# Attention in one layer: PV in two halves of queries, two PSUM banks for its sums, and the division moved from VectorE to GpSimd

**Trace summary.** The page is one execution under the profiler, slowest core; times in us unless marked ns, Lnnn a source line. Parts: engine busy times, 40 slices in busy tenths (PEclk is TensorE's granted clock), DMA queues, the critical chain, the costliest instruction groups (busy, mean ns, idle before and its releaser), DMA issues.

```text
span 527.3 us, 8265 instructions
## 1 busy us (share of the span) xinstructions
PE 512.8 (97%) x3066; PEld 258.3 (49%) x3066; DVE 412.8 (78%) x771; ACT 333.1 (63%) x616; POOL 113.5 (22%) x111
## 2 busy tenths in 40 slices
PE   8999899999999999999999999999999999999997
PEld 4564433333334333333334443334333369898987
DVE  7369789999998899999888999999992039375271
ACT  2341278787887878788777768888788861322140
POOL 3042996000001340000220005660000001650000
PEclk9899899999999999999999999999999999999999
DMA  8268500431403044042204314040000000101011
GB/s 262 68 98 126 188 1 2 62 44 18 61 12 51 1 62 62 1 61 30 33 2 62 44 17 59 3 61 2 1 1 2 0 2 1 40 1 40 1 41 40
DMA packets 12554, 21.90 MB, mean 42 GB/s; under 512 B 2274, under 2 KB 8964, under 8 KB 12036
## 3 DMA queue, kind: packets, MB, share of 16 engines
q1 hardware_dynamic: 11564, 20.14, 22.7%
q10 hardware_dynamic: 952, 1.25, 0.8%
HBM read 6.57 MB, written 2.10 MB: 16 GB/s over the span
## 4 chain that ended last, share of the span: by engine, by line
PE 86%; ACT 4%; SPq 3%; DMA 3%; DVE 2%; issue 1%; ACTq 0%; POOL 0%; POOLq 0%
PE psum L712 23%; PE psum L675 20%; PE psum L683 19%; PE psum L695 12%; SPq L355 3%; PE psum L642 3%; ACT probs L798 3%; PE psum L624 2%; PE psum L611 2%; DVE neg_half L946 1%; PE psum L594 1%; DMA stack<-parts 1%; DMA attn<-in_L_cond_wt_attn 1%; PE psum L544 1%; ACT out_t L843 1%
## 5 line engine op out<-in xcount | busy, mean ns | idle before, releaser
L946 DVE TENSOR_REDUCE neg_half<-psum 128x1 f32<-128x512 f32 x512 | 320.3, 683 | 27.4 <-PE psum L683 22.9
L798 ACT ACTIVATE probs<-psum 128x512 f32<-128x512 f32 x512 | 269.3, 604 | 73.2 <-PE psum L695 72.9
L695 PE MATMUL psum<-stack 49*128 49x512 f32 x512 | 184.2, 451 | 1.6 <-ACT probs L798 0.2
L683 PE MATMUL psum<-stack 48*128 48x512 f32 x512 | 169.1, 438 | 3.3 <-ACT probs L798 3.2
L683 PEld LDWEIGHTS psum<-stack 48*128 48x128 f32 x512 | 78.9, 185 | 135.1 <-ACT probs L798 72.8
L712 PE MATMUL psum<-probs,v_sb 128*17 128x512 f32 x1024 | 134.7, 598 | 0.3 <-ACT probs L798 0.2
L695 PEld LDWEIGHTS psum<-stack 49*128 49x128 f32 x512 | 78.7, 184 | 35.6 <-ACT probs L798 29.3
L806 ACT ACTIVATE hid_full<-psum,cols 128x512 f32<-128x512 f32 x32 | 21.7, 688 | 50.7 <-PE psum L675 50.7
L675 PE MATMUL psum<-w_high,stack 128*128 128x256 f32 x256 | 46.9, 283 | 0.0
L464 POOL CAST parts<-full 128x512 fp32r<-128x512 f32 x12 | 7.3, 610 | 175.3 <-DMA stack<-parts 149.1
L675 PE MATMUL psum<-xn_of,w_high 128*128 128x512 f32 x128 | 41.0, 402 | 0.0
(11 more groups left out here) (87 smaller groups left out, 401.8 us busy)
## 6 DMA issues: line engine op xcount, KB each, us to landing
stack<-parts SPq DMA_DIRECT2D x90, 128.0 KB, 4.5
w_sb<-in_L_cond_w SPq DMA_DIRECT2D x2, 1024.0 KB, 9.3
out_dram<-x_sb SPq DMA_DIRECT2D x8, 256.0 KB, 2.2
x_sb<-in_x SPq DMA_DIRECT2D x3, 512.0 KB, 7.5
stack<-parts SPq DMA_DIRECT2D x9, 64.0 KB, 2.4
x_sb<-in_x ACTq DMA_DIRECT2D x1, 512.0 KB, 3.5
attn<-in_L_cond_wt_attn ACTq DMA_DIRECT2D x1, 512.0 KB, 7.0
attn<-in_L_cond_wt_ffn SPq DMA_DIRECT2D x1, 512.0 KB, 8.2
```

Source lines behind the costliest of these rows:

```text
L683: nc.tensor.matmul(psum[:, bank["M", unit, side, h], :], stack_side(p, h, KS, 0)[:, qc * P:(qc + 1) * P], stack_side(p, h, KS, 1)[:, side ...
L695: nc.tensor.matmul(psum[:, bank["E", step, j], :], stack_side(p, h, KS + 1, 1)[:, kc * P:(kc + 1) * P], queries[:, half, :, :], start=True ...
L798: nc.scalar.activation(probs[:, step % PROBS, j, :], psum[:, bank["E", step, j], :], ACT.Exp, scale=SCALE).then_inc(act_done, 1)
L946: nc.vector.tensor_reduce(neg_half[:, p % 2, side, TB * h + qc:TB * h + qc + 1], psum[:, bank["M", unit, side, h], :], axis=AX_X, op=ALU.m ...
```

**Timings so far.**

- time, median of 3 runs: 530.13 us (527.17 to 531.13)
- profiled execution, its own time: 529.1 us
- its span: 527.3 us
- busy: TensorE, VectorE, ScalarE, GpSimd: 512.8, 412.8, 333.1, 113.5 us
- busy in 170 to 260 us (90 us): TensorE, VectorE, ScalarE, GpSimd: 88.86, 83.25, 71.15, 13.08 us
- busy in 420 to 527 us (107 us): the same: 102.78, 54.59, 32.40, 18.13 us

**Computes.**

```python
xn = modulate(layernorm(x), t_emb @ wt_attn + bt_attn)
q, k, v = (heads(xn @ w + b) for w, b in ((wq, bq), (wk, bk), (wv, bv)))   # 2 x 16 x 1024 x 16
attn = softmax(q @ k.T / sqrt(16))
x = x + (merge(attn @ v) @ wo + bo)
xn = modulate(layernorm(x), t_emb @ wt_ffn + bt_ffn)
out = x + (gelu(xn @ w1 + b1) @ w2 + b2)
```

**Modification.** PV of a step that has no projection, A, O or N piece and isn't the first of its pair is issued as two halves of 256 queries, one in the middle of the step and one at its end; other steps keep one PV of 512. Even and odd pairs sum into two banks, 7 and 6, so that six banks are left for the rest. ScalarE, not VectorE, copies the turned maxima and, for all pairs but the last, the transposed sums, into memory of weights that are no longer needed; GpSimd then makes the reciprocals (a power of -1) and the product. The copy of a pair's sums to out_t stands later in ScalarE's order. There are four buffers for projections in place of three, one projection group begins two steps earlier, two A pieces stand two steps later, and the fill matmuls of the steps ahead of the first PV are placed anew.

```diff
-    FULLS = 3
+    FULLS = 4
...
-    PV_AT, W_AT = 2, 4
+    TURN_AT = 4
...
+        sums_sb = [w[:, :, :].rearrange("p c d -> p (c d)")[:, 0:2 * TB * VW].rearrange("p (t h w) -> p t h w", t=TB, h=2)
+                   for w in (wq_sb, wk_sb)]
+
         psum = ctx.enter_context(nc.psum_tensor("psum", [P, 8, 512], F32))
-        PV_BANK = 7
+
+        PV_BANKS = (7, 6)
...
-        ON_VECTOR = ("turn", "out", "O", "Y")
+        ON_VECTOR = ("O", "Y")
...
-        for p in range(PAIRS):
-            spread(TB * (p + 1) - LEAD, 1, pieces(("turn", p, 0)))
-            if p + 1 < PAIRS:
-                spread(TB * (p + 1), 1, pieces(("out", p, 0)))
+        for p in range(PAIRS - 1):
+            spread(TB * (p + 1), 1, pieces(("out", p, 0)))
+
+        turned_in = {TB * (p + 1) - LEAD: ("turn", p, 0) for p in range(PAIRS)}
         spread(-LEAD, 2, pieces(("Q", 1, 1), ("T", 2, 0), ("T", 2, 1), ("V", 2, 0), ("V", 2, 1)))
-
-        spread(-LEAD + 6, 2, pieces(("K", 1, 1), ("T", 3, 0), ("T", 3, 1), ("V", 3, 0), ("V", 3, 1)))
+        spread(-LEAD + 4, 2, pieces(("K", 1, 1), ("T", 3, 0), ("T", 3, 1), ("V", 3, 0), ("V", 3, 1)))
...
         spread(91, 1, pieces(*[("N", tg, c) for tg in (0, 1) for c in range(DC)]))
-        spread(99, 1, pieces(("A", 2, 0), ("A", 3, 0)))
+        spread(101, 1, pieces(("A", 2, 0), ("A", 3, 0)))
...
+        def in_halves(s):
+
+
+            return s % TB != 0 and not any(piece[0] in "QKOAN" for piece in side_work[s])
+
+
+        sums_after = {}
+        for p in range(PAIRS - 1):
+            last_step = TB * p + TB - 1
+            sums_after.update({last_step + 1: (p, 1)} if in_halves(last_step) else {last_step: (p, 2)})
...
         def sequence(s):
 
             unit, step = s + LEAD, s + AHEAD
             maxima, scores = unit < STEPS, 0 <= step < STEPS
             line = []
+
+
+
+            fill = []
+            if s < 0:
+                weighing = []
+                if scores:
+                    fill = [(2, 256), (4, 256)]
+                elif not side_work[s] and s not in turned_in:
+                    fill = [(4, 512)]
+            elif s % TB == 0:
+                weighing = [(2, slice(0, 512))]
+            elif in_halves(s):
+                weighing = [(2, slice(0, 256)), (4, slice(256, 512))]
+            else:
+                weighing = [(2, slice(0, 512))]
             for couple in range(4):
-                if couple == PV_AT and s >= 0:
-                    line.append("PV")
-                if couple == W_AT:
-                    line.append("W")
+                line += [("PV", queries) for at, queries in weighing if at == couple]
+                line += [("Z", n) for at, n in fill if at == couple]
+                if couple == TURN_AT and s in turned_in:
+                    line.append("turn")
                 if maxima:
                     line.append(("M", M_ORDER[couple]))
                 if scores:
                     line.append(("E", couple))
-            if PV_AT == 4 and s >= 0:
-                line.append("PV")
-            if W_AT == 4:
-                line.append("W")
+            line += [("PV", queries) for at, queries in weighing if at == 4]
+            line += [("Z", n) for at, n in fill if at == 4]
+            if TURN_AT == 4 and s in turned_in:
+                line.append("turn")
+            line.append("W")
             return line
 
         def reader(item):
-            return "hidden" if item[0] == "H" else "vector" if item[0] in ON_VECTOR or item[0] == "M" else "scalar"
+            if item[0] == "H":
+                return "hidden"
+
+            return "vector" if item[0] in ON_VECTOR + ("M",) or item == ("out", PAIRS - 1, 0) else "scalar"
...
-            free, last = {n: 0.0 for n in range(7)}, {n: None for n in range(7)}
+            free, last = {n: 0.0 for n in range(6)}, {n: None for n in range(6)}
...
-                visit(piece, 0.4, range(4) if n < DC else (0, 1, 2, 3, 5, 6))
+                visit(piece, 0.4, range(4) if n < DC else (0, 1, 2, 3, 5))
...
 
+            def divide(p):
+
+                b, c, head = pair_of(p)
+                feats = slice(c * P + head * HD, c * P + (head + 2) * HD)
+                rs = rsum[:, :].rearrange("p (t h) -> p t h", t=TB)
+                if p:
+                    pool.wait_ge(attn_ready, p)
+                pool.wait_ge(*finished(("out", p, 0)))
+                nc.gpsimd.tensor_tensor(rs, sums_sb[p % 2][:, :, :, HD], minus_one[:, :, :], ALU.pow).then_inc(rsum_ready, 1)
+                pool.wait_ge(rsum_ready, p + 1)
+                nc.gpsimd.tensor_tensor(attn_of[b][:, :, feats].rearrange("p t (h d) -> p t h d", h=2),
+                                        sums_sb[p % 2][:, :, :, 0:HD], rs.unsqueeze(3).broadcast_to([P, TB, 2, HD]),
+                                        ALU.mult).then_inc(attn_ready, 1)
+
             def root2(b):
 
...
+            nc.gpsimd.memset(minus_one[:, :, :], -1.0).then_inc(minus_one_made, 1)
+            nc.gpsimd.memset(minus_half[:, :], -0.5).then_inc(minus_half_made, 1)
+            pool.wait_ge(minus_one_made, 1)
+            for p in range(4):
+                divide(p)
             split_block(2)
+            divide(4)
             add_bo(1)
+            for p in range(5, 8):
+                divide(p)
             split_block(3)
-            nc.gpsimd.memset(minus_half[:, :], -0.5).then_inc(minus_half_made, 1)
+            for p in range(8, 10):
+                divide(p)
             root2(0)
             pool.wait_ge(rstd2_ready, 1)
             for t in range(TB):
                 normalise2(nc.gpsimd, t)
+            divide(10)
 
             pool.wait_ge(w_split, 2)
             for tg in range(TG):
                 if tg == 2:
+                    for p in range(11, PAIRS - 1):
+                        divide(p)
                     add_b2(0)
                     root2(1)
...
                     nc.tensor.transpose(to[0:2 * TB, 0:P], neg_max[:, p % 2, :].bitcast(F32),
-                                        ident[:, :]).then_inc(dve_psum, 1)
+                                        ident[:, :]).then_inc(act_psum, 1)
                 elif kind == "out":
                     _, p, _ = item
                     pe.wait_ge(out_t_ready, p + 1)
                     for t in range(4):
                         last = nc.tensor.transpose(to[:, t * P:(t + 1) * P], out_t[:, t * P:(t + 1) * P], ident[:, :])
-                    last.then_inc(dve_psum, 1)
+                    last.then_inc(act_psum if reader(item) == "scalar" else dve_psum, 1)
                 elif kind == "A":
                     _, tg, c = item
                     b = tg // 2
-                    pe.wait_ge(*finished(("out", PER_BLOCK * (DC * b + c + 1) - 1, 0)))
+                    p = PER_BLOCK * (DC * b + c + 1) - 1
+                    if p == PAIRS - 1:
+                        pe.wait_ge(*finished(("out", p, 0)))
+                    pe.wait_ge(attn_ready, min(p + 1, PAIRS - 1))
...
-            def weigh_values(step):
+            def weigh_values(step, queries):
...
-                    if p:
-
-                        pe.wait_ge(out_t_ready, p)
+                    if p >= 2:
+
+                        pe.wait_ge(out_t_ready, p - 1)
                 for j in range(4):
-                    last = nc.tensor.matmul(psum[32 * j:32 * j + VW, PV_BANK, :],
-                                            v_sb[:, b, kc, c * (H // DC) + head + j % 2, :], probs[:, step % PROBS, j, :],
-                                            start=(kc == 0), stop=(kc == TB - 1))
-                last.then_inc(pv_step, 1)
+                    last = nc.tensor.matmul(psum[32 * j:32 * j + VW, PV_BANKS[p % 2], queries],
+                                            v_sb[:, b, kc, c * (H // DC) + head + j % 2, :], probs[:, step % PROBS, j, queries],
+                                            start=(kc == 0), stop=(kc == TB - 1 and queries.stop == 512))
+                if queries.stop == 512:
+                    last.then_inc(pv_step, 1)
...
+
+            zero_sums(1, 512, 1)
             for s in range(-LEAD, STEPS):
...
                 for token in sequence(s):
-                    if token == "PV":
-                        weigh_values(s)
+                    if token[0] == "PV":
+                        weigh_values(s, token[1])
+                    elif token[0] == "Z":
+
+                        zero_sums(1, token[1], 1)
+                    elif token == "turn":
+                        side_piece(*turned_in[s], 0)
                     elif token == "W":
...
-                if kind == "T":
+                if kind == "turn":
+                    if which >= 2:
+
+                        act.wait_ge(max_row_in[which % 2], 32 * (which // 2))
+                    nc.scalar.copy(neg_max_t[:, which % 2, :], src[0:2 * TB, 0:P]).then_inc(act_done, 1)
+                elif kind == "T":
...
+                elif kind == "out":
+                    if which >= 2:
+
```

(88 more changed lines are left out.)

**Effect.** New time over old: 0.9935, so faster.

| | kernel before | changed kernel |
|---|---|---|
| time, median of 22 runs each | 527.92 us (526.79 to 531.13) | 526.18 us (521.17 to 539.47) |
| ratio, 95% interval | | 0.9935 [0.9917, 0.9953] |
| profiled execution, its own time | 529.1 us | 529.85 us |
| its span | 527.3 us | 527.8 us |

The account below looks back on a forecast made before the run. The prediction took TensorE, and almost as tightly VectorE, to bound the attention steps. Gains of 2 to 5 us in the pairs and 1 or 2 us before the first PV, against 3 us for added starts, gave about -3 us: 527 us (518 to 536).

Parts of the forecast that it names:

- each added start: On TensorE, about 81 steps issue PV twice; an estimated 0.04 us for each extra start costs 3 us.
- case against a gain: On TensorE, a split costing a tenth of PV's 0.98 us loses 8 us over 81 steps; 537 us; slower: 0.23.
- the time between two PVs: TensorE in a plain step: 2.63 us from PV to PV, PV holding 0.98 and eight score matmuls 1.65.
- shorter blocks of PV: TensorE in the pairs: they starve the readers less, one source of 0.15 to 0.3 us gained per pair.
- VectorE's relief: VectorE in the pairs: 0.94 us less work each; its shorter queue is one source of 0.15 to 0.3 us gained.
- second bank: Sums of a pair: next pair starts without the copy, one source of 0.15 to 0.3 us gained per pair.
- losing a bank: In steps with a whole PV, one bank fewer costs something; no size given.
- the fourth buffer and the earlier side work: Ahead of the first PV: these may give 1 or 2 us.

**Why the prediction was right, and where its steps were wrong.**

Forecast was 527 us (518 to 536), most likely within 1% of the kernel before; measured were 526.18 us and a ratio of 0.9935 [0.9917, 0.9953]. That the number is right is in part luck. The forecast of 3 us gained was the sum of 2 to 5 us gained in the pairs of heads, 1 or 2 us ahead of the first PV, and 3 us lost by issuing PV in two halves. Measured was a sum of larger terms that nearly cancel. They can be read where TensorE's clock does not fall, in the trace of the changed kernel with one small VectorE operation made as a reduction (see below): eight of the pairs gain 7.1 us, the other pairs give back 4.4, and the stretch ahead of the first sums gains 3.3. The changed kernel as it is loses part of these 6 us again by falls of the clock.

**The main cause.** The gain in the pairs comes from the plain ones, whose 8 steps hold no projection or other side work: 20.48 us in place of 21.43. It needs both parts of the change together, as far as it was tried. In numbers, per plain pair:

| PSUM banks for the rest | PV | who reads the turned maxima and the sums | us per plain pair |
|---|---|---|---|
| 7 | whole | VectorE (kernel before) | 21.43 |
| 7 | whole | ScalarE, GpSimd | 21.76 |
| 6 | whole | ScalarE, GpSimd | 22.38 |
| 6 | halves | VectorE | 21.97 |
| 6 | halves | ScalarE, GpSimd (changed kernel) | 20.48 |

With the moved reads in place, the seventh bank given up costs 0.62 us and the halves bring back 1.90. A whole PV holds TensorE for 0.98 us, and the score matmuls around it wait for banks. In both kernels with a whole PV and the moved reads, VectorE has read its tiles out by the end of PV, and the chain of waits goes from TensorE over a 0.70 us reduction and back, in some steps or in all. In the kernel before the chain stays on TensorE, but the weight load of a step's last score matmul waits for ScalarE to empty a bank, and that matmul takes 0.50 us in place of 0.24. With a half of 0.56 us after every four score matmuls neither is left in the chain, and a step takes 2.45 us in place of 2.63. The moved reads make the room for it: VectorE was busy for 20.68 us of a plain pair before and for 19.93 us after, so with its old work VectorE alone would have needed more than the 20.48 us that the pair now takes.

Halves on seven banks were not tried. So what the second sum bank is worth by itself stays open, and so does whether halves would gain there without the moved reads.

**The split's price and yield.** The prediction put each added start at an estimate of 0.04 us, a figure that no run shows, and its case against a gain said "TensorE has no idle time to hide it in". The price was 2 x 0.56 - 0.98 = 0.14 us per step, over three times the estimate and more than the 0.098 us of that case. But the eight score matmuls of the step fell from 1.65 to 1.33 us: part of the time between two PVs, which the prediction counted as the matmuls' own, was waiting for banks. That is the step that was wrong. The prediction did name shorter blocks of PV "which starve the readers less" among its gains; it is the size that it missed. The profile's busy share hid it: TensorE counted as busy for 88.86 of 90 us before, and for 79.88 of 80 us after, at a rate 4.6% higher in the plain pairs. The Trainium skill, "Perfetto Trace Analysis", section Identifying the Most-Contended Engine, says that the busy share of matmuls is not a good measure of how near TensorE is to its limit, because they are pipelined; this trace agrees, 97% busy over the span and still 0.95 us per plain pair to be had.

**The yield per pair.** Forecast were 0.15 to 0.3 us per pair, in all pairs; measured 0.95 us in the plain ones. VectorE's relief was thought to help in part by itself; alone, with PV whole and on seven banks, it made the pair 0.33 us longer (21.76 us). So the three sources of the forecast (shorter PV, second bank, relief) do not add up but depend on one another.

**What was given back.** The prediction said in words that losing a bank "costs something in steps with a whole PV" and gave it no number. In the trace without a fall, pairs 4, 8, 9, 10 and 11, whose side work keeps many PVs whole, are 0.24 + 0.26 + 1.01 + 0.54 + 0.44 = 2.5 us longer than before, and the last two pairs 1.19 + 0.68 = 1.9 us, against 7.1 us gained in the others. In the pair with the first output projections the bank is the larger part of it: 25.16 us with the moved reads on seven banks, 26.42 on six with PV whole, and 26.39 with halves elsewhere. At the end it is the bank as well: with the moved reads and whole PVs on seven banks the last two pairs took 19.69 and 15.04 us, as before the change (19.62 and 15.03); with whole PVs there on six, 19.97 and 17.37; with halves, 20.81 and 15.71.

**Ahead of the first PV.** Forecast were 1 or 2 us from the fourth buffer and the earlier side work. In the two traces compared it was 94.68 - 91.36 = 3.3 us. The kernel before has an idle time of TensorE of 2.26 us at 52.5 us, behind ScalarE's wait for a free buffer, and its granted clock is at 0.60 on average from 56 to 60 us; with the change and no hold-up neither is there. The 3.3 us are probably too much for a usual run, as the profiled execution of the kernel before, at 529.1 us, was 1.2 us above the median. Which of the moves ahead of the first PV brings the gain was not tried.

**What the prediction did not see: the clock.** The changed kernel's runs reach from 521.17 to 539.47 us, and their mean granted clock from 1.00 down to 0.96. In the profiled run TensorE's granted clock is at 0.53 on average from 80 to 90 us, most of it at 0.50 (1.2 GHz), and the first sums are transposed at 97.14 us, 5.8 us later than without a fall (91.36). Ahead of the fall stands a small VectorE operation with two inputs in SBUF, the minimum that closes a pair's maxima. Where it meets a GpSimd operation it is held up to that operation's end, 1.90 us in place of 0.18 in the profiled run, and TensorE idles 1.22 us behind it, before the clock falls. The kernel before has the same GpSimd operations, but there the minimum came between two of them. The Trainium skill, "SBUF — State Buffer", section Who interferes with whom, says that a VectorE instruction with two SBUF inputs contends with a GpSimd instruction that reads SBUF, and that a tensor_reduce on trn2 never does; the traces agree with both (1.90 us ending with the GpSimd operation; 0.186 to 0.189 us in all 16 cases once it was made a reduction). With the reduction the changed kernel took 522.54 us, 521.55 to 523.47, at a ratio of 0.9894 [0.9869, 0.9920]. So without the hold-ups the change is worth 1.06%, of which they take 0.4% in the measured ratio. Cutting only the longest GpSimd operations into eight pieces left the spread (523.92 to 538.60 us), as in its trace the same minimum met a 1.27 us operation one pair earlier.

Two things are open. A fall does not follow every such idle time: in two traces of variants TensorE idled 1.10 and 1.16 us at 55 to 58 us behind the same operation, and the clock stayed at 1.00. And the four runs with the reduction came from another chip than four of the six variants, while the chip of the 22 runs is not on record. On that other chip a kernel with the held-up minimum and whole PVs had no long fall either (528.18 to 534.11 us). So it is likely, but not shown, that the reduction alone ended the spread.

**What to carry to other kernels.**

A long block on one engine in front of engines that share PSUM banks can be paid again around the block, as waits for banks; splitting it can be worth more than its added starts, even where TensorE counts as 97% busy. Moving work off the second-busiest engine gains only if the order of the first engine lets it: try the two together, and price each resource given up (a bank) on the stretches that the change does not improve. Where work on GpSimd or VectorE moves in time, look at every VectorE operation with two SBUF inputs, however small, that stands on the path to TensorE; here the GpSimd operations were old, and the minimum moved into one of them.

**What the runs showed of the hardware.**

- A 128x16 tensor_tensor of VectorE took 1.90 us behind a GpSimd operation of 4.55 us and 1.14 us behind one of 1.27 us, in place of 0.18; as a tensor_reduce with one input it took 0.19 us in the middle of such an operation.
- An idle time of TensorE of 1.0 to 1.2 us was followed, in four of six traces with one, by a granted clock of 0.50 for 10 to 24 us, and in the other two by none. In the kernel before, one of 2.26 us was followed by a clock of 0.50 from 57 to 60 us.
- GpSimd's power of -1 on 128x16 took 2.91 us, where VectorE's reciprocal of the same had taken 0.25 us; the product that followed took 0.62 us on GpSimd for 0.42 us on VectorE.
- The four PV matmuls of a step, side by side in one bank, took 0.98 us for 512 queries and 0.56 us for 256.
